# Ahead of the routing steps, ahead of the table load: order of issue on GpSimd and ScalarE in an SSD and mixture-of-experts kernel

### Which function is being tuned?

```python
h = rmsnorm(layernorm(x), w_norm_in)
z, x, B, C, dt_raw = split(h @ w_in_proj)          # 256, 256, 8*64, 8*64, 8
x = silu(causal_conv4(x) + conv_b)
dt = softplus(dt_raw @ w_dt + b_dt) averaged per head
# scan over chunks, 8 heads, state 32 x 64 each:
y = (exp(cumulated decays, masked) * (C @ B^T)) @ x + exp(lcs) * C @ state
state = total_decay * state + (decay to the end * x)^T @ B
y = rmsnorm((y + D * x) * silu(z), w_norm_out) @ w_out_proj
x = x + layernorm(layernorm(x) + y)
```

### What was edited?

On GpSimd, in slot 0, the seven routing steps and the scatter go behind the weighted x and the decayed state. In slot 2 `pool_norm` goes ahead of the whole of `pool_tile`. In slot 0 the gate goes ahead of `pool_post2`. On ScalarE, in slot 3, the copy of c0 goes ahead of the decay rows and so ahead of the table load. The Silu of x goes from right behind the table load to behind the copies of the turned x and B. h of group g + 2 goes from the end of slot 3 to the end of slot 2. No instruction is added or taken away, and TensorE's, VectorE's and SyncE's programs are untouched.

```diff
--- before.py
+++ after.py
@@ -1003,10 +1003,9 @@
     def pool_tile(pl, t, i, g, par, tp, first_tile):
         if not first_tile:
             pool_squares(pl, t - 1, 1 - tp)
-        for q, n in plan("scatter", g, i):
-            if n == 0:
-                pool_gap(pl, q)
-            pool_scatter(pl, q, n)
+        if i:
+            for q, n in plan("scatter", g, i):
+                pool_scatter(pl, q, n)
         pl.wait_ge(xtok_ready.sem, xtok_ready.of(t))
         if due(t - 1):
             pl.wait_ge(ss_done.sem, ss_done.of(t - 1))
@@ -1021,6 +1020,10 @@
                          state[:, 1 - tp, :, :, :].rearrange("p j q d -> p (j q) d"),
                          edec[:, DI:].rearrange("p (h o) -> p h o", o=1).to_broadcast([P, NH, HD]),
                          ALU.mult).then_inc(dec_ready.sem, 1)
+        if i == 0:
+            for q, n in plan("scatter", g, i):
+                pool_gap(pl, q)
+                pool_scatter(pl, q, n)
 
     def pool_gate(pl, t, i, g, par, tp):
         if i == 0:
@@ -1433,11 +1436,12 @@
         if i == 1 and due(g - 1):
             act_rms(act, g - 1, 1 - par, 1)
         if i == TG - 1:
+            if f is not None:
+                act_front(act, f, fu, fr, "c0")
             act_decay_rows(act, t)
             if f is not None:
                 act.preload_act_table_set("silu_and_others")
-                act_x_silu(act, f, fu)
-        if f is not None and i:
+        if f is not None and i in (1, 2):
             for key in SOON[i]:
                 act_front(act, f, fu, fr, key)
         if not begin:
@@ -1449,6 +1453,8 @@
             act_decay_rows(act, t)
         if i == 0 and due(g - 2):
             act_ln2(act, g - 2, 1)
+        if f is not None and i == 3:
+            act_x_silu(act, f, fu)
         if f is not None and i == 1:
             act_softplus(act, f, 0)
         if f is not None:
@@ -1472,7 +1478,7 @@
             act_route_scale(act, q, 1)
         if i == 1 and due(g - 1):
             act_post(act, g - 1, 1 - par)
-        if i == 3 and norm:
+        if i == 2 and norm:
             act_h(act, g + 2, par, dyn)
         if i == 3:
             if f is not None:
@@ -1524,19 +1530,19 @@
         dve_state(dve, t, tp, end_of_batch)
 
     def pool_body(pl, t, i, g, f, par, tp, fr, dyn, norm, moe, seq, end_of_batch, begin, fu):
+        if i == 2 and norm:
+            pool_norm(pl, g + 2, dyn)
         pool_tile(pl, t, i, g, par, tp, begin)
         if i == 0:
             if f is not None:
                 pool_history(pl, f, fu, fu == 0)
-        if i == 2 and norm:
-            pool_norm(pl, g + 2, dyn)
         for q in plan("norm", g, i):
             pool_route_norm(pl, q)
         if isinstance(t, int) and t == 8:
             pool_pair_biases(pl)
+        pool_gate(pl, t, i, g, par, tp)
         if i == 0 and g >= 2:
             pool_post2(pl, g - 2)
-        pool_gate(pl, t, i, g, par, tp)
 
     def over_sequences(eng, body, moe):
         for u in range(GB):
```

### What did one profiled run look like?

One profiled execution on the slowest core, in us unless ns is written; L12 is line 12 of the kernel. 1 busy time (PEld: TensorE's weight loads), 2 busy tenths in 40 slices (PEclk: granted clock), 3 DMA queues, 4 the chain that ended last, 5 costly groups with the idle time before them and its releaser, 6 DMA issues.

```text
span 877.3 us, 24778 instructions
## 1 busy us (share of the span) xinstructions
PE 775.2 (88%) x7882; PEld 673.4 (77%) x7882; DVE 696.3 (79%) x2234; ACT 636.9 (73%) x1575; POOL 467.4 (53%) x910
## 2 busy tenths in 40 slices
PE   5699999999989899998989999998779799999990
PEld 3578787777778777777877777776678699999990
DVE  6677687887979797897979889788778678888880
ACT  5778878787777877787677878765468577777771
POOL 6232343244545545454544645454565877777785
PEclk9999999999999999999999999999889999999995
DMA  7200000010101113030112000000155376666630
GB/s 193 48 2 6 6 3 18 3 36 11 48 13 56 49 31 88 10 95 12 27 41 70 16 9 11 12 11 23 48 158 141 114 212 182 177 186 187 181 105 0
DMA packets 61321, 57.94 MB, mean 66 GB/s; under 512 B 17863, under 2 KB 45021, under 8 KB 61195
## 3 DMA queue, kind: packets, MB, share of 16 engines
q1 hardware_dynamic: 56235, 47.80, 20.9%
q0 software_dynamic: 4960, 8.58, 2.9%
HBM read 44.14 MB, written 19.99 MB: 73 GB/s over the span
## 4 chain that ended last, share of the span: by engine, by line
PE 59%; issue 14%; POOL 13%; ACT 6%; DVE 4%; DMA 2%; POOLq 1%; SPq 0%; DVEq 0%; ACTq 0%
PE bank L948 7%; PE bank L707 6%; POOL out_dram L2257 6%; PE bank L874 6%; PE bank L709 5%; PE bank L708 5%; PE bank L931 4%; POOL moe_y L2252 4%; PE bank L861 4%; PE bank L917 3%; PE bank L892 3%; PE bank L937 3%; PE bank L885 3%; PE bank L697 2%; ACT xt L773 2%
## 5 line engine op out<-in xcount | busy, mean ns | idle before, releaser
L1032 POOL TENSOR_TENSOR y<-y,zt 128x256 f32<-128x256 f32 x64 | 47.0, 734 | 182.1 <-DVE y L1059 174.0
L960 ACT ACTIVATE m<-bank 128x512 f32<-128x512 f32 x128 | 69.0, 592 | 79.7 <-PE bank L861 79.7
L2164 PE MATMUL bank<-moe_w,moe_hid 128*128 x728 | 106.5, 276 | 0.0
L707 PE MATMUL bank<-thi,whi 128*128 128x512 f32 x224 | 98.0, 438 | 6.4 <-DVE cs L817 2.8
L2257 POOL DMA_INDIRECT out_dram<-moe_y,moe_token x91 | 91.1, 1001 | 20.0 <-issue 10.1
L2127 PE MATMUL bank<-moe_h_turned,moe_w_now 128*128 128x128 f32 x728 | 99.0, 281 | 0.4 <-DMA moe_w_now<-pair_weights 0.4
L2164 PEld LDWEIGHTS bank<-moe_w,moe_hid 128*128 128x128 f32 x728 | 96.0, 192 | 0.0
L1001 POOL TENSOR_TENSOR ysum<-y 128x128 f32<-128x128 f32 x64 | 35.6, 557 | 110.2 <-ACT y L985 110.2
L1041 DVE TENSOR_TENSOR mg<-bank,m 128x512 f32<-128x512 f32 x128 | 82.4, 685 | 14.4 <-PE bank L874 7.0
L2127 PEld LDWEIGHTS bank<-moe_h_turned,moe_w_now 128*128 128x128 f32 x728 | 90.9, 196 | 0.8 <-issue 0.6
L709 PE MATMUL bank<-thi,wlo 128*128 128x512 f32 x224 | 91.1, 407 | 0.0
(11 more groups left out here) (249 smaller groups left out, 2170.2 us busy)
## 6 DMA issues: line engine op xcount, KB each, us to landing
moe_w_now<-pair_weights SPq DMA_DIRECT2D x91, 259.0 KB, 2.9
moe_block_in<-pair_rows SPq DMA_DIRECT2D x91, 66.5 KB, 2.4
pair_weights<-in_L_ffn_W_dram SPq DMA_DIRECT2D x31, 128.0 KB
parts<-csplit SPq DMA_DIRECT2D x128, 8.0 KB
rows<-csplit SPq DMA_DIRECT2D x128, 4.0 KB
pair_rows<-spare_row SPq DMA_DIRECT2D x29, 66.5 KB
out_dram<-moe_y,moe_token POOLq DMA_INDIRECT x91, 3.3
pair_rows<-xall,row_index POOLq DMA_INDIRECT x64, 2.6
```

The lines of the kernel that those rows point to most:

```text
L707: PE.matmul(bank[:], whi[:, w], thi[:], start=True, stop=False)
L960: SE.activation(m[:, b, :, :].rearrange("p h l -> p (h l)"), banks[2 + b][:], ACT.Exp).then_inc(m_ready.sem, 1)
L2164: mm = PE.matmul(o, hid[:, u % HID, k, n, :], w2[:, bass.ds(e, 1), n, :].rearrange("p o d -> p (o d)"), start=False, stop=n == FB - 1, ski ...
```

### How fast was the old version?

| | us |
|---|---|
| median of 3 runs | 879.07 |
| lowest and highest | 876.79, 880.56 |
| the profiled execution | 879.74 |
| its span | 877.3 |
| attention stage in it | about 43 to 640 |

### Did it help?

The edit saved 2.7% of the run time.

Median 855.81 us in 4 runs (851.03 to 858.53) against 879.68 for the kernel before in the same call: 0.9728, 95% interval 0.9679 to 0.9778. The forecast was 849, in a range of 837 to 866, so the change brought 24 us where 30 were expected. The profiled execution took 858.53 (span 856.2), 21.2 less than the 879.74 on which the sum was made. It is the slowest of the four: its mean granted clock was 0.965, that of the fastest, 851.03 us, was 0.98.

What follows compares the result with a forecast made beforehand. TensorE, busy 88% of the span, was held mainly by stalls ahead of x's transposes and the state products. 18.4 + 11.0 - 5.0 + 5.5 = 29.9 us off 879.7 gave 849.8, against the median 849; range 837 to 866.

Steps and rivals of the forecast that it cites:

- Routing steps, 18.4 us: Slot 0: with routing steps and scatter behind the weighted x, TensorE's stall ahead of the state products goes, 18.4 us gained.
- clock, 5.5: TensorE's clock falls behind the slot 0 stall, four groups at 1.38 us each, expected to vanish: 5.5 us gained.
- The gate at nothing: Slot 0: gate ahead of GpSimd's big addition, whose result slot 1's transposes want several us later, priced at nothing.
- c0, 11.0 us: Slot 3: c0 copied earlier, row copies become the next limit; 0.73 of 1.43 us gained over 15 groups, bounds 9 to 16.
- Norm steps, -5.0: Slot 2: norm steps stretched beside convolution steps delay the sum of squares, 0.45 us lost in each of 11 groups.
- The last group, 1.0 us: Last group's slot 0 stall of 1.9 us: 1.0 of it taken as gained, as TensorE also waits for ScalarE's copies and state.
- both stalls go and nothing takes their place: Rival: waits ahead of x's transposes and the state products vanish with the clock falls, 46.2 us gained, 834 us; chance 0.10.
- VectorE as the bound: Rival: GpSimd's big addition and norm steps stretch VectorE's convolution steps, 10 us, clock falls may stay, 865 us; chance 0.22.
- The row copies setting the end of the seam altogether: Rival: copies ready only at 331.6 end slot 3, so the c0 part is worth nothing, 861 us; chance 0.10.

Runs made afterwards that it cites:

- the split early: Changed kernel with VectorE's split of the log decays ahead of the decayed scores in slot 3: 839.07 us, 0.9511 to the kernel before.
- the kernel with the two moves alone: Kernel before with routing steps and scatter behind the weighted x and the gate ahead of post2's addition, nothing on ScalarE: 856.00 us, 0.9723.
- only the early split: Kernel before with nothing but VectorE's split of the log decays ahead of the decayed scores in slot 3: 881.03 us, 1.0007.
- the early split with the norm steps back: Changed kernel with VectorE's split ahead of the decayed scores and the norm steps behind the tile's work in slot 2: 835.97 us, 0.9475.
- the runs without the gate's move: Changed kernel with the gate behind post2's addition again, 863.44 us; kernel before with only routing steps and scatter behind the weighted x, 872.08 us.
- c0 alone: Kernel before with c0 copied ahead of the decay rows and table load and Silu of x behind the copies of x and B: 868.52 us, 0.9846.

### Why was the prediction right or wrong?

**Routing steps, 18.4 us, and clock, 5.5: right in sum.** The two moves of GpSimd's slot 0 bring 24 us alone, where 23.9 were worked out. The stall's releaser and its 1.55 us a group are confirmed: 38.25 to 36.66 without a clock fall. The rest of the sum, +6.0 us by the forecast, came to nothing, so 856 lies in the range by these two moves alone.

**The gate at nothing: wrong as a term.** The text tied the end of L1059's stretch to the gate's move, but priced the move at zero and gave all of the 18.4 to the routing steps. Putting it back costs 6.4 us. The transposes of slot 1, which were looked at, were not what it delays; VectorE's dt of slot 1 was.

**c0, 11.0 us: the mechanism right, one step wrong.** In undisturbed groups the seam gained 1.43 - 0.73 = 0.70 us against 0.73 forecast, with the copies as the new end, 1.82 us after the fourth issue instead of the 1.74 taken. The Trainium skill (DMA: Bandwidth & Descriptors, Anatomy of one DMA) has a fixed part of about 2.0 us, for a DMA issued from GpSimd; the trace's 1.82 us for SyncE's copies, with issue and wake-up in it, is nearer the 1.74. The step that failed is that the copies "hang on VectorE's split, which hangs on the scores, and so do not move". The split did start where it had stood behind the scores, but it met GpSimd's work of slot 3, which the same edit had made earlier, and took 1.11 us instead of 0.55. The first four seams gained 0.3 us together where 2.9 were forecast, and all of them came to 21.4 - 14.0 = 7.4 us, below the low bound of 9. That the stretch, and not something else in these groups, kept the copies late is read from the rows. With the split early it is never stretched and these waits are gone, but that run also issues the copies earlier, so no run takes the stretch away alone.

**Norm steps, -5.0: mechanism and size right.** L917 comes 0.45 us later, the very figure, in 11 groups (5.0 us), though the waits show only 0.29 of it (3.2 us). The whole slot takes 10.9 us in place of 10.4. The run that put the norm steps back expected only the 3.2. It gained nothing, since the move had also held the split at a harmless distance from the scatter, by the rows of that run.

**The clock with all edits: wrong.** None of the falls was expected. Two came in the middle groups, behind waits of 1.28 and 1.49 us, which the term for c0 had not foreseen. This is most of why c0, norm and h net to nothing against the kernel with the two moves alone, in the profiled executions. Behind the fourth seam the two are level (L861 at 178.24 against 178.12). Over the next three groups, with the two falls, the changed kernel loses 2.8 us (291.57 against 288.67), and it takes 2.1 of them back up to 545 us (546.06 against 545.31). Where fewer falls come the three edits may pay: the fastest executions are 851.03 and 854.72 us, but one of each shows nothing yet.

**The last group, 1.0 us: more than right in the group, lost behind it.** Its slot 0, from L861 to L861, takes 6.74 us (from 582.52), before 8.86 (from 603.26). Slots 1 and 2 give 0.4 back. There TensorE now waits 1.05 us for the sum of squares (L917, at 593.77), where it waited 0.75 for ScalarE's copy of B (at 616.38). GpSimd's timeline shows what holds it:

```profile
591.40 0.72 POOL L1035 TENSOR_TENSOR y<-y,zt 128x256 f32<-128x256 f32 x1 [0.55 <-issue]
592.09 1.18 POOL L1133 TENSOR_TENSOR xall<-ob,xall 128x512 f32<-128x512 f32 x1
593.23 0.44 POOL L1001 TENSOR_TENSOR ysum<-y 128x128 f32<-128x128 f32 x1
```

The big addition used to fit into GpSimd's wait for y (L1130 at 611.65, ahead of the gate at 614.30). Now it lies between the gate and the squares. No run moved it in the last group alone. With the gate back this wait is gone, and one of 1.52 us for VectorE's state (L892) stands in its place. From the last decay products to the end the changed kernel then takes 251.8 us and the kernel before 250.5, which eats most of the 1.7. In the changed kernel TensorE's clock stays at 0.50 from 610 us to 624, where before it was back at 1.00 for 638 to 640. The kernel before with only the early split has 251.9 us there too, so this need not be the change.

**Of the rivals**, "both stalls go and nothing takes their place" (834) is about what the early split with the norm steps back measured, 836, and not this change. VectorE as the bound (865) came near to the runs without the gate's move (863 and 872), in which TensorE waits for VectorE. The row copies setting the end of the seam altogether came near to true in the six seams with the long waits only.

### What carries over to other kernels?

When a stall ahead of a merge goes, look up not only which chain ends next there but whether that chain's own producers now run beside another engine's work; here two VectorE instructions, 0.5 us together, that took 1.1 are most of what the first four seams lacked, by the rows. Two moves in one slot should be priced together, as one may only pay with the other. And an edit that measures as nothing can still be the one that opens the next: the early split was worth 0 before the change and 2% after it.

### What did the runs show of the hardware?

- The split (L828, two inputs in SBUF, 128x128) takes 0.29 us alone and 0.60 beside GpSimd's decayed state. Beside an indirect DMA's issue (1.0 to 1.1 us) it goes by how far into the issue it starts: 0.29 us in the nine cases of the changed kernel at 0.16 to 0.18 us; in the runs with c0 alone and with the norm steps back, 0.81 in eleven cases at 0.30 to 0.32 and 0.29 in seven at 0.29 to 0.30; and 0.64 in the last seam of all three, at 0.48 to 0.49. The Trainium skill (SBUF — State Buffer, Who interferes with whom) has a VectorE instruction with two SBUF inputs contend with a GpSimd one that reads SBUF; the 0.60 agrees. The 0.81 and 0.64 beside a scatter point to its issue holding the split too.
- VectorE's 0.42 us addition took 1.71 to 2.57 us in slot 0 of the routing groups where GpSimd's 128x512 addition (1.2 us) ran beside it. With the gate back the addition of VectorE starts at 300.77, 0.67 us ahead of GpSimd's (301.44), and takes 2.16 us: it is held although it came first, and longer than the other lasts.
- A wait of 1.28 us was followed by a clock of 1.2 GHz, one of 1.24 (norm steps back, at 363.37) was not, and 1.43 us at L885 never was in the kernel before. At the second seam a wait of 1.59 us (changed kernel, L861 at 105.44) was followed by no fall and one of 1.60 (gate back, at 107.18) by one, and so was one of 1.14 (c0 alone, at 103.36). The length of the gap alone did not decide.
- SyncE's issue of a row copy takes 0.65 us in most cases, but once 1.47 (at 249.32 in the changed kernel), which made the 1.49 us wait. Three issues of the other copies of the split took 1.1 to 1.5 us there as well.
